# Attention and top-2 experts: last values computed first, b2 and eight tiles' pairs summed in one bank

### Which function is being tuned?

```python
xn = layernorm(x)
q, k, v = xn @ Wq.T + bq, xn @ Wk.T + bk, xn @ Wv.T + bv
attn = softmax(causal(q @ k.T * d ** -0.5)) @ v
probs = softmax(xn @ Wr + br)                  # 16 experts
topv, topi = top_k(probs, 2)
gate = sum(one_hot(topi, 16) * topv[..., None])
h = relu(einsum('bsd,edh->bseh', xn, W1) + b1) # 512 hidden values
y = einsum('bseh,ehm->bsem', h, W2) + b2
out = x + attn + einsum('bse,bsem->bsm', gate, y)
```

### What was edited?

The values of tiles 14 and 15 are computed before and between the first slot products, in the bank of the other tiles. The b2 products of tiles 0 to 7 start the sums that their pairs are added to, so one VectorE addition reads both; b2 of tiles 8 to 15 goes to two banks of its own and is added after the VectorE combination of their pairs. TensorE now sums the pairs of 8 tiles (before: 12), VectorE combines those of 8 (before: 4). The pairs are loaded in another order and to the memory of W2, not to that of the slots; SP waits for all 47 scatters as before. The stores are five instead of six.

```diff
-    SUM_TILES = [(0, 4), (4, 8), (8, 10), (10, 12)]
+    SUM_TILES = [(0, 4), (4, 6), (6, 8)]
...
-        pairs = flat_slots[:, 0:NT * K * D].rearrange("p (t k d) -> p t k d", k=K, d=D)
+        pairs = w2[:, :, :].rearrange("p e h -> p (e h)")[:, 0:NT * K * D].rearrange("p (t k d) -> p t k d", k=K, d=D)
...
             for n in range(NYB):
                 sp.wait_ge(y_sent[n], 16 * len(range(n, TILES, NYB)))
-            for n in (0, 1, 6, 2, 3, 7, 4, 5):
+            for n in (4, 5, 0, 6, 1, 7, 2, 3):
                 sp.dma_start(pairs[:, TYL * n:TYL * n + TYL, :, :],
                              pairs_v[:, TYL * n:TYL * n + TYL, :, :]).then_inc(pairs_in[n], 16)
-            for n, (a, z) in enumerate(((12, 14), (0, 4), (14, 16), (4, 8), (8, 10), (10, 12))):
+            for n, (a, z) in enumerate(((8, 12), (12, 16), (0, 4), (4, 6), (6, 8))):
...
+            attended(NT - 2)
             def pairs_of(n):
...
             slot_parts(0)
             slot_parts(1)
+            attended(NT - 1)
             pairs_of(0)
...
             def combine(n):
-                dve.wait_ge(pairs_in[n], 16)
+                here = slice(G * n, G * n + G)
+                for c in range(TYL * n, TYL * n + TYL):
+                    dve.wait_ge(pairs_in[c], 16)
                 for k in range(K):
-                    for t in range(TYL * n, TYL * n + TYL):
+                    for t in range(G * n, G * n + G):
                         ins = dve.scalar_tensor_tensor(out=xin[:, t, :], in0=pairs[:, t, k, :],
                                                        scalar=gate[:, k, t:t + 1], in1=xin[:, t, :], op0=ALU.mult,
                                                        op1=ALU.add)
-                    if k + 1 < K:
-                        step(ins)
-                ins.then_inc(res_done, 1)
+                    step(ins)
+                add_bank(n - NG // 2, pT[n % 2], G * n, G * n + G)
+
+            def add_bank(n, bank, a, z):
                 dve.wait_ge(sum_done, n + 1)
-                dve.tensor_tensor(xin[:, a:z, :], pA(n)[:, 0:(z - a) * D].rearrange("p (t d) -> p t d", d=D),
+                dve.tensor_tensor(xin[:, a:z, :], bank[:, 0:(z - a) * D].rearrange("p (t d) -> p t d", d=D),
                                   xin[:, a:z, :], ALU.add).then_inc(res_done, 1)
-            attended(NT - 2)
-            attended(NT - 1)
-            for g, bank in enumerate((pT[1], pA(3), pT[0], pT[1])):
-                add_bias(g, bank)
-            dve.wait_ge(b2_added, NG)
-            combine(6)
-            add_sums(0)
-            combine(7)
-            add_sums(1)
-            add_sums(2)
-            add_sums(3)
+            dve.wait_ge(o_read, NT)
+            for n in range(NG // 2, NG):
+                combine(n)
+            for n, (a, z) in enumerate(SUM_TILES):
+                add_bank(NG // 2 + n, pA(n), a, z)
...
+            attend(NT - 2)
             slot_transpose(0)
             slot_transpose(1)
+            attend(NT - 1)
             for n in range(NW):
                 pe.wait_ge(w2_in[n], 16)
             addresses(0)
...
-            attend(NT - 2)
             pe.wait_ge(b2_in, 16 * 2 * G)
             pe.wait_ge(denseT_copied, 1)
-            bias_products(0, pT[1])
-            attend(NT - 1)
             pe.wait_ge(relu_done, TILES)
-            bias_products(1, pA(3))
-            bias_products(2, pT[0])
-            pe.wait_ge(b2_added, 1)
-            bias_products(3, pT[1])
+            for n in range(NG // 2, NG):
+                biases(G * n, G * n + G, pT[n % 2], True).then_inc(sum_done, 1)
             for n, (a, z) in enumerate(SUM_TILES):
                 pe.wait_ge(diag_done, K * z)
-                if n == 3:
-                    pe.wait_ge(b2_added, 2)
+                biases(a, z, pA(n), False)
                 for i, t in enumerate(range(a, z)):
                     if t % TYL == 0:
                         pe.wait_ge(pairs_in[t // TYL], 16)
                     for k in range(K):
-                        ins = pe.matmul(pA(n)[:, i * D:(i + 1) * D], diag[k][:, t, :], pairs[:, t, k, :], start=(k == 0),
-                                        stop=(k == K - 1))
+                        ins = pe.matmul(pA(n)[:, i * D:(i + 1) * D], diag[k][:, t, :], pairs[:, t, k, :], start=False,
+                                        stop=(t == z - 1 and k == K - 1))
                 ins.then_inc(sum_done, 1)
```

More of the change, by code:

```diff
@@ L242, in attention_and_top2_experts @@
         denseT_copied = sem("denseT_copied")
-        b2_done = sem("b2_done")
-        b2_added = sem("b2_added")
         proj_done = sem("proj_done")
@@ L301, in attention_and_top2_experts @@
         LOW_LATE = {j: (j + 3,) for j in range(1, E - 3)}
-        def bank_of(t):
-            return pO[0] if t < NT - LAST else pO[(TILES - NT + t) % 2]
         @block.sync
@@ L356, in _ @@
                 sp.wait_ge(y_sent[n], 16 * len(range(n, TILES, NYB)))
-            for n in (0, 1, 6, 2, 3, 7, 4, 5):
+            for n in (4, 5, 0, 6, 1, 7, 2, 3):
                 sp.dma_start(pairs[:, TYL * n:TYL * n + TYL, :, :],
                              pairs_v[:, TYL * n:TYL * n + TYL, :, :]).then_inc(pairs_in[n], 16)
-            for n, (a, z) in enumerate(((12, 14), (0, 4), (14, 16), (4, 8), (8, 10), (10, 12))):
+            for n, (a, z) in enumerate(((8, 12), (12, 16), (0, 4), (4, 6), (6, 8))):
                 sp.wait_ge(res_done, n + 1)
                 sp.dma_start(out_v[:, a:z, :], xin[:, a:z, :]).then_inc(out_sent, 16)
-            sp.wait_ge(out_sent, 16 * 6)
+            sp.wait_ge(out_sent, 16 * 5)
         @block.gpsimd
@@ L701, in gates @@
                 dve.tensor_tensor(dense[:, :, 0:E], at[:, 0, :, :], at[:, 1, :, :], ALU.add).then_inc(gates_done, 1)
[L703 to L709, removed]
             def factors():
@@ L762, in attended @@
                 dve.wait_ge(o_done, t + 1)
-                dve.scalar_tensor_tensor(out=xin[:, t, :], in0=bank_of(t)[:, 0:D], scalar=rinv[:, t:t + 1],
+                dve.scalar_tensor_tensor(out=xin[:, t, :], in0=pO[0][:, 0:D], scalar=rinv[:, t:t + 1],
                                          in1=xin[:, t, :], op0=ALU.mult, op1=ALU.add).then_inc(o_read, 1)
@@ L846, in combine @@
                                                        op1=ALU.add)
-                    if k + 1 < K:
-                        step(ins)
-                ins.then_inc(res_done, 1)
-            def add_sums(n):
-                a, z = SUM_TILES[n]
+                    step(ins)
+                add_bank(n - NG // 2, pT[n % 2], G * n, G * n + G)
+            def add_bank(n, bank, a, z):
                 dve.wait_ge(sum_done, n + 1)
-                dve.tensor_tensor(xin[:, a:z, :], pA(n)[:, 0:(z - a) * D].rearrange("p (t d) -> p t d", d=D),
+                dve.tensor_tensor(xin[:, a:z, :], bank[:, 0:(z - a) * D].rearrange("p (t d) -> p t d", d=D),
                                   xin[:, a:z, :], ALU.add).then_inc(res_done, 1)
-            attended(NT - 2)
-            attended(NT - 1)
-            for g, bank in enumerate((pT[1], pA(3), pT[0], pT[1])):
-                add_bias(g, bank)
-            dve.wait_ge(b2_added, NG)
-            combine(6)
-            add_sums(0)
-            combine(7)
-            add_sums(1)
-            add_sums(2)
-            add_sums(3)
+            dve.wait_ge(o_read, NT)
[3 more added lines that the diff above has]
+                add_bank(NG // 2 + n, pA(n), a, z)
         @block.tensor
@@ L982, in dense_transposes, with biases @@
                 ins.then_inc(denseT_done, 1)
-            def bias_products(g, bank):
-                pe.matmul(bank[:, :], denseT[:, g * P:(g + 1) * P], b2rows[:, :, :].rearrange("p t d -> p (t d)"),
-                          start=True, stop=True).then_inc(b2_done, 1)
+            def biases(a, z, bank, alone):
+                g, first = a // G, a % G
+                return pe.matmul(bank[:, 0:(z - a) * D], denseT[:, g * P:(g + 1) * P],
+                                 b2rows[:, first:first + z - a, :].rearrange("p t d -> p (t d)"), start=True, stop=alone)
             def factor_rows(bank):
@@ L1027, in attend @@
                     pe.wait_ge(pt_dve, sum(u % TB + 1 > G for u in range(t + 1)))
-                if t >= NT - LAST:
-                    pe.wait_ge(y_done, TILES - NT + t + 1)
-                elif t >= 1:
+                if t >= 1:
                     pe.wait_ge(o_read, t)
@@ L1037, in attend @@
                 for j in range(i + 1):
-                    ins = pe.matmul(bank_of(t)[:, 0:D], probsT[t % 2][:, j // G, j % G * P:(j % G + 1) * P],
+                    ins = pe.matmul(pO[0][:, 0:D], probsT[t % 2][:, j // G, j % G * P:(j % G + 1) * P],
                                     v[:, t // TB * TB + j, :], start=(j == 0), stop=(j == i))
@@ L1136, in result @@
                 else:
-                    pe.wait_ge(o_read, NT - LAST)
+                    pe.wait_ge(o_read, NT)
                     pe.wait_ge(cf_done, 1)
```

### What did one profiled run look like?

How to read it: one execution, slowest core, us unless ns; L and a number is a source line. 1 busy time by engine, 2 the same in 40 slices (tenths; PEclk the granted TensorE clock), 3 DMA queues, 4 the chain that set the end, 5 groups by cost and what they waited for, 6 DMA issues and landing times.

```text
span 182.1 us, 4882 instructions
## 1 busy us (share of the span) xinstructions
PE 161.7 (89%) x1480; PEld 142.9 (78%) x1480; DVE 112.7 (62%) x436; ACT 117.3 (64%) x347; POOL 103.9 (57%) x150
## 2 busy tenths in 40 slices
PE   6699974989998988459999999999999899999863
PEld 6686572656886756349999999989999899998553
DVE  2958685899758598337888845454454445431663
ACT  3586888876746665109999668878888686750000
POOL 7833888888888888100655556555565546565000
PEclk9999999999999999978999999999999999999999
DMA  5799999111154201154545441001100000100696
GB/s 154 156 340 406 404 410 381 46 37 45 34 162 132 63 29 44 38 130 97 126 100 141 104 117 47 15 12 44 35 29 33 24 26 30 45 13 4 200 311 182
DMA packets 22433, 21.62 MB, mean 119 GB/s; under 512 B 3605, under 2 KB 16227, under 8 KB 22408
## 3 DMA queue, kind: packets, MB, share of 16 engines
q1 hardware_dynamic: 19880, 17.06, 30.4%
q0 software_dynamic: 2528, 4.24, 6.7%
HBM read 14.94 MB, written 7.32 MB: 122 GB/s over the span
## 4 chain that ended last, share of the span: by engine, by line
PE 40%; POOL 34%; issue 12%; DMA 6%; DVE 2%; SPq 1%; ACT 1%; POOLq 1%; DVEq 0%
PE pO L1140 17%; POOL slots_dram L419 17%; POOL tick L421 9%; PE pS L1127 5%; POOL pairs_dram L427 5%; PE pS L1129 5%; PE pS L1128 5%; DMA slots<-pairs_dram 3%; PE pT L1095 2%; PE pS L1181 2%; DMA pairs_dram<-ybuf,pair 1%; ACT xT L551 1%; DMA slots_dram<-rows,slotrow 1%; DMA slots<-slots_dram 1%; PE pS L918 1%
## 5 line engine op out<-in xcount | busy, mean ns | idle before, releaser
L427 POOL DMA_INDIRECT pairs_dram<-ybuf,pair x47 | 46.3, 985 | 47.0 <-DVE ybuf L822 39.3
L551 ACT ACTIVATE xT<-pS,b1t 128x128 f32<-128x128 f32 x188 | 55.1, 403 | 21.9 <-PE pS L1129 21.9
L1140 PE MATMUL pO<-w,xT 128*128 x376 | 51.9, 282 | 0.0
L1140 PEld LDWEIGHTS pO<-w,xT 128*128 128x128 f32 x376 | 45.6, 192 | 0.0
L419 POOL DMA_INDIRECT slots_dram<-rows,slotrow x32 | 31.1, 972 | 13.6 <-POOL tick L421 8.6
L1127 PE MATMUL pS<-xT,w1hi 128*128 128x128 f16 x188 | 35.0, 223 | 2.7 <-DVE xT L815 2.3
L814 DVE CAST xT<-pT 128x128 f16<-128x128 f32 x47 | 13.7, 291 | 34.7 <-PE pT L1095 33.6
L1128 PE MATMUL pS<-xT,w1hi 128*128 128x128 f16 x188 | 35.0, 223 | 0.0
L1129 PE MATMUL pS<-xT,w 128*128 128x128 f16 x188 | 35.0, 223 | 0.0
L1127 PEld LDWEIGHTS pS<-xT,w1hi 128*128 x188 | 21.6, 115 | 3.6 <-DVE xT L815 2.7
L1038 PEld LDWEIGHTS pO<-v,probsT 128*128 128x128 f32 x144 | 17.4, 191 | 7.0 <-ACT probsT L528 4.7
(11 more groups left out here) (159 smaller groups left out, 247.0 us busy)
## 6 DMA issues: line engine op xcount, KB each, us to landing
w<-in_L_ffn_W SPq DMA_DIRECT2D x8, 1024.0 KB, 13.6
slots<-slots_dram SPq DMA_DIRECT2D x47, 65.0 KB, 1.9
slots<-pairs_dram SPq DMA_DIRECT2D x8, 256.0 KB, 5.1
slots_dram<-slots SPq DMA_DIRECT2D x16, 65.0 KB, 3.0
xin<-in_L_attn_x SPq DMA_DIRECT2D x4, 256.0 KB, 3.2
pairs_dram<-ybuf,pair POOLq DMA_INDIRECT x47
slots_dram<-rows,slotrow POOLq DMA_INDIRECT x32
out<-xin SPq DMA_DIRECT2D x4, 128.0 KB, 2.1
```

Source lines behind the costliest of these rows:

```text
L427: pool.indirect_dma_start(pairs_dram, bass.IndirectOffsetOnAxis(ap=pair[:, j:j + 1], axis=0), ybuf[:, j % NYB, :], None, bounds_check=NT * ...
L551: ins = nc.scalar.activation(hid[:, j % NHB, here], pA(j)[:, here], ACT.Relu, bias=b1t[:, c, j:j + 1])
L1140: ins = pe.matmul(pO[r % 2][:, 0:D], hid[:, r % NHB, c * P:(c + 1) * P], second_weights(r, c), start=(c == 0), stop=(c == NCH - 1))
```

### How fast was the old version?

| | |
|---|---|
| median time (183.49 to 184.73) | 183.66 us |
| the profiled execution's own time | 183.87 us |
| its span | 182.1 us |
| PE busy | 161.7 us (89%) |
| DVE busy | 112.7 us (62%) |
| ACT busy | 117.3 us (64%) |
| POOL busy | 103.9 us (57%) |
| last slot product on PE starts, scatter of the last slot tile starts | 163.46, 166.03 us |
| first load of pairs issued | 168.72 us |
| last addition starts | 179.42 us |

### What was predicted before the run?

TensorE was to bound the expert stage, then pair loads, VectorE's additions and stores the end. With the start's -1.0 us inside the +0.5 for the last addition, 183.66 + 0.5 + 0.1 gave about 184.2 us, range 182.7 to 185.6.

### Did it help?

The kernel now needs 1.3% more time.

The changed kernel takes 185.56 us (median of 10, 184.92 to 186.54) against 183.69 us for the kernel before, run beside it (median of 10, 181.48 to 185.22): ratio 1.0127, 95% interval 1.0086 to 1.0168. It is slower by 1.3%. (Ratios leave disturbed executions out, so they can differ a little from the quotient of two medians.) The profiled execution took 187.15 us, more than any of those ten, with a span of 185.4 us and a mean granted clock of 0.954; before it was 183.87, 182.1 and 0.991. The 3.3 us between the two spans are more than the typical difference, so the first thing to read is where this trace differs by chance.

What follows compares the result with a forecast made beforehand.

Steps and rivals of the forecast that it cites:

- 768 KB are stored in the last 2 us, for which I add 0.1 us: At the end: storing 768 KB, before 384 KB, in the last 2 us adds 0.1 us behind the last addition.
- Taking the value products from the end brings nothing, since TensorE waited there: At the end: removing the value products saves no time, because TensorE waited there for the first pairs until 171.8 us.
- VectorE's doubled combination: At the end: VectorE combines eight tiles' pairs, not four, taking 5.0 us instead of 2.5; last addition +0.5 us.
- Net gain at the start: Start of expert stage: full clock gives 1.3 us, tile 15's values cost 0.3; net -1.0 us lasts to the last scatter.
- if instead the clock still falls at the start, 185.5 us: At the first slots: the granted clock falls despite the moved products, giving 185.5 us; no separate chance given.

### Why was the prediction wrong?

The forecast was 184.2 us, no clear change, with slower by over 1% as unlikely; measured were 185.56 us and 1.0127. The main cause is the rearranged end: with the end rearranged and the values left late, the kernel took 186.2 us against 183.6; with the values moved and the end left alone, 184.0 us. In the traces it grew, from the issue of the first load of pairs to the end of the span, from 13.4 to 15.7 us. The forecast had 14.9 us for it and 1.0 us gained at the start; it was 0.7 us short at the end, and most executions lack some 0.6 us of the gain (an estimate: 185.56 - 183.66 - 2.3 leaves -0.4 us for the start).

- **"768 KB are stored in the last 2 us, for which I add 0.1 us": this step failed.** By the order of the program the last four stores, 768 KB, begin only when VectorE has combined and added tiles 12 to 15. From the issue of the first of them it was 4.6 us to the end of the span (180.77 to 185.4 us), where the forecast's times leave 3.9. The DMA engines were 93% busy from 181.6 to 184.4 us. With 24 idle products in TensorE's wait the last addition came 1.6 us sooner after the first load (11.79 against 13.39 us), but the span ended only 0.5 us sooner (15.2 against 15.7), and these are the 0.45 us by which the sixth load landed sooner. From the store of tiles 12 to 15 it was again 4.6 us, 3.4 of them behind the last addition; the median, 186.2 us, was no lower. In the changed kernel itself 2.3 us pass behind the last addition, as before, only because that addition was late too. No run changed the stores, so their price is read from traces and not shown by an experiment.
- **"Taking the value products from the end brings nothing, since TensorE waited there": it looked at the wait and not at the clock, and TensorE's sums had no term at the end.** Before, value and b2 products had kept TensorE busy until 171.3 us, 0.5 us before the first pairs. With the end rearranged and the values left late it waited 3.4 us, with the values moved too 5.9 us; both times its granted clock fell to 0.50 before the sums. Two tiles then took up to 2.08 us to sum instead of 0.91, and the last addition waited 0.90 us for TensorE. This path and that of the stores end together in the changed kernel, so removing this one alone brought no measured time. The move of the values is also not what brought the fall by itself: with the values left late the time was 186.2 us, with them moved 185.56. With the b2 products taken out of the chain of sums and the wait left empty the clock fell to 0.50 all the same, and the last addition came 13.12 us after the first load. The page "TensorE: Matmul & The Clock Gate" of the Trainium skill (Part 1, the HAM clock gate) says that throttled is the default state and that activity is what releases it; by that rule the end is as this trace shows it.
- **VectorE's doubled combination: right in kind.** Its second batch was to follow the sixth load, 7.9 us after the first issue, and to need about 4.7 us with the additions; it followed at 7.95, and its own work came to 4.6 us by the rows. It matters because the stores stand behind it. With these 24 products kept and VectorE combining two tiles as soon as their own load was there, the store of tiles 12 to 15 went out 0.7 us sooner, the span ended 14.4 us after the first load, and the kernel took 184.92 us.
- **Net gain at the start, -1.0 us, "carried through to the last scatter": right in mechanism, missing in most executions.** The clock stayed at 1.00 at the first slots as forecast, and in an execution with a full clock in attention the loads of pairs started 1.55 us earlier. But TensorE's 3.26 us of waiting for the slots, read as room for 1.7 us of products, were also what hid the variations of attention. In many executions the clock falls there once or twice for 3.3 us, the first time behind a wait of 2.3 us for the first softmax. With the values left late and one such stretch, TensorE ended attention at 76.65 us, not 74.79, and the first hidden product still started at 80.14 us (80.12 before): the slack had hidden it. With the values moved and two stretches it started as late as 82.70 us. With the first wait filled, and the end of before, the moved values gave 182.61 us, 0.993 of before, and without that fill 184.24 us, 1.0005.
- **The chance fall named as "if instead the clock still falls at the start, 185.5 us"** met the measured time by luck: the clock did not fall there but in attention and at the end.

The sum with the sizes measured, for an execution with a full clock in attention: 183.7 - 1.5 at the start + 2.3 at the end = 184.5 us, an estimate; the three changed executions with the least lost clock (0.972) took 184.92 to 185.08. The other nine had lower mean clocks and took 185.12 to 187.15.

### What carries over to other kernels?

Price what stands behind the last addition, too: an engine that finishes sooner brings nothing where the stores behind an earlier step end last, and a batch that gates most of the stores is worth splitting first. Before work is moved out of a wait into an earlier gap, ask at both ends what TensorE's clock will do: work that costs nothing because the engine waits there may be what keeps it at full clock for what follows. A gap ahead of a fixed arrival is slack that absorbs the spread of the stage before it; price what fills it against a slow execution of that stage, not against the one profiled. And where executions fall into groups by mean granted clock, compare within the groups, or fill the wait that makes them, before medians are read. The mean counts the stretches at half clock and does not tell where they lie: one in a wait costs nothing.

### What did the runs show of the hardware?

- A wait of 2.3 us at 28 us came ahead of a fall of TensorE's granted clock to 0.50 from about 31 to 34 us in seven of ten traces, with attention the same in all; in three it stayed at 1.00. An idle wait at the end came out both ways too: with only the values moved the clock stayed at 1.00 over 3.5 us (166.9 to 170.4 us), and with only the end rearranged it fell to 0.50 within 3.4 us. The same page of the Trainium skill says, in the same part, that the monitor runs free and isn't reset when a kernel starts; the spread between executions agrees, but no run here shows the cause.
- The second fall, at 55 us, had no idle wait ahead of it: TensorE counts as busy for all of 52.4 to 54.3 us, with eight products of 16 rows and 48 columns in 2.06 us. All four traces that show it also have the fall at 31 us, and with the first wait filled neither appeared. The small products are not enough to bring it about: the same eight start at 50.5 to 52.4 us in traces without the second fall, three of which have the first. What does is open.
- Nine identity products of 2.0 us, computing nothing of use, moved the median from 184.24 to 182.61 us (1.0005 and 0.993 of the kernel before, run beside each).
- The last 768 KB of stores kept the DMA engines 97% busy at 279 GB/s for 2.8 us in the kernel with the filled wait at the end (180.0 to 182.8 us), and the span ended 0.9 us later.
